# A paged attention kernel: the cache by whole blocks, and an image of the last blocks for new rows

**Trace summary.** The page is one execution under the profiler, slowest core; times in us unless marked ns, Lnnn a source line. Parts: engine busy times, 40 slices in busy tenths (PEclk is TensorE's granted clock), DMA queues, the critical chain, the costliest instruction groups (busy, mean ns, idle before and its releaser), DMA issues.

```text
span 171.7 us, 2578 instructions
## 1 busy us (share of the span) xinstructions
PE 102.1 (59%) x831; PEld 83.4 (49%) x831; DVE 91.6 (53%) x269; ACT 85.3 (50%) x295; POOL 81.6 (48%) x79
## 2 busy tenths in 40 slices
PE   0098883894459675560421011115999999999762
PEld 0076683782247464450210000005978879887641
DVE  4678997640436997613013000002579788797870
ACT  1564943700137885924222000001599999999730
POOL 0457877777747787777777777740000000000000
PEclk9999999567556999999555555555799999999999
DMA  4627952545630101011032131100001000000010
GB/s 127 174 68 196 250 141 77 149 135 147 174 92 18 35 26 37 17 36 38 15 92 67 44 92 47 36 14 0 8 26 34 4 31 11 23 31 6 31 34 31
DMA packets 11843, 11.22 MB, mean 65 GB/s; under 512 B 5064, under 2 KB 10364, under 8 KB 11829
## 3 DMA queue, kind: packets, MB, share of 16 engines
q0 software_dynamic: 3504, 5.99, 12.9%
q1 hardware_dynamic: 7606, 4.58, 10.0%
q10 hardware_dynamic: 720, 0.49, 1.1%
HBM read 12.40 MB, written 2.11 MB: 85 GB/s over the span
## 4 chain that ended last, share of the span: by engine, by line
issue 35%; PE 27%; ACT 13%; DMA 9%; DVE 7%; POOL 3%; another core or an unknown queue 2%; SPq 2%; POOLq 0%; ACTq 0%
PE bank L975 5%; PE bank L1084 4%; ACT qbd L564 4%; PE bank L1137 4%; PE bank L1097 3%; PE bank L1125 3%; POOL KV L413 3%; DMA cond_col<-cond 3%; DVE Pm L878 2%; DMA wsel<-cond_w,cond_col 2%; DVE nmax L868 2%; ACT PT L611 2%; DMA KV<-new_rows,idx_new 2%; PE bank L1063 2%
## 5 line engine op out<-in xcount | busy, mean ns | idle before, releaser
L401 POOL DMA_INDIRECT KV<-kv_rows,idx_cache x32 | 34.7, 1085 | 11.3 <-issue 9.4
L868 DVE TENSOR_REDUCE nmax<-bank 128x2 f32<-128x320 f32 x32 | 15.1, 490 | 44.2 <-PE bank L1084 30.7
L413 POOL DMA_INDIRECT KV<-new_rows,idx_new x32 | 33.8, 1055 | 9.8 <-issue 9.8
L590 ACT ACTIVATE Pm<-bank,nmax 128x160 f32<-128x160 f32 x64 | 24.7, 399 | 15.4 <-issue 10.9
L975 PE MATMUL bank<-wqkv_sb,x1T 128*128 128x128 f32 (+1 forms) x96 | 24.3, 412 | 11.1 <-ACT sq L445 3.4
L975 PEld LDWEIGHTS bank<-wqkv_sb,x1T 128*128 128x128 f32 x96 | 18.8, 255 | 16.1 <-issue 10.6
L1084 PE MATMUL bank<-KT,qbd 128*128 128x160 f32 x128 | 23.8, 309 | 3.6 <-issue 3.6
L1125 PE MATMUL bank<-sq,KV 128*32 128x64 f32 x256 | 9.6, 228 | 24.3 <-issue 24.3
L1084 PEld LDWEIGHTS bank<-KT,qbd 128*128 128x128 f32 x128 | 20.3, 198 | 5.9 <-issue 5.3
L1125 PEld LDWEIGHTS bank<-sq,KV 128*32 128x32 f32 x256 | 7.3, 115 | 27.1 <-issue 26.2
L618 ACT COPY oT<-bank 128x256 f32<-128x256 f32 x8 | 3.0, 380 | 26.3 <-remote 24.7
(11 more groups left out here) (124 smaller groups left out, 178.4 us busy)
## 6 DMA issues: line engine op xcount, KB each, us to landing
x_sb<-x SPq DMA_DIRECT2D x2, 512.0 KB, 6.0
new_rows<-newkv SPq DMA_DIRECT2D x4, 256.0 KB
out<-x SPq DMA_DIRECT2D x8, 128.0 KB, 1.7
wqkv_sb<-w_qkv SPq DMA_DIRECT2D x2, 256.0 KB, 3.0
KV<-kv_rows,idx_cache POOLq DMA_INDIRECT x32
KV<-new_rows,idx_new POOLq DMA_INDIRECT x32
maskR<-mask_band SPq DMA_DIRECT2D x1, 320.0 KB
wo_sb<-w_o SPq DMA_DIRECT2D x1, 256.0 KB
```

What stands on the lines that cost most here:

```text
L401: pool.indirect_dma_start(KV1[:, b, :], None, kv_rows, bass.IndirectOffsetOnAxis(ap=idx_cache[:, b:b + 1], axis=0), bounds_check=NPHYS * B ...
L413: pool.indirect_dma_start(KV1[:, b, :], None, new_rows, bass.IndirectOffsetOnAxis(ap=idx_new[:, b:b + 1], axis=0), bounds_check=ROWS - 1, ...
L590: nc.scalar.activation(Pm[:, q % 2, half, i, :], ps_S[n % 3][:, half, :], ACT.Exp, bias=nmax[:, n, half:half + 1], accum_out=psum_e[:, n, ...
L868: nc.vector.tensor_reduce(nmax[:, n, :], ps_S[n % 3], X, ALU.max, negate=True).then_inc(max_done, 1)
```

**Old kernel.**

| what | before |
|---|---|
| time, median of 3 | 174.49 us (173.56 to 185.66) |
| the profiled execution: its time, its span | 173.56 us, 171.7 us |
| mean granted TensorE clock | 0.821 |
| busy: PE, DVE, ACT, POOL | 102.1, 91.6, 85.3, 81.6 us |
| gathers of cache rows, L401 | 32, 34.7 us on POOL |
| gathers of new rows, L413 and L408 | 32 and 8, 33.8 and 8.7 us on POOL |
| moved by all DMA queues | 11.22 MB in 11843 packets |
| the chain that ended last: issue, PE, ACT | 35%, 27%, 13% of the span |

**Computes.**

```python
x = x + einsum('bct,bcd->bdt', x, weights[cond])
q, k, v = (x @ Wq.T, x @ Wk.T, x @ Wv.T)         # by heads
q, k = rope(rms(q, q_scale), pos), rope(rms(k, k_scale), pos)
slot, off = pos // BLOCK, pos % BLOCK            # pos = kv_len + t
blk = take_along_axis(block_tables, slot, axis=1)
k_blocks = k_blocks.at[blk, :, off, :].set(k)
v_blocks = v_blocks.at[blk, :, off, :].set(v)
k_all, v_all = k_blocks[block_tables], v_blocks[block_tables]
scores = einsum('bghtd,bgsd->bghts', q, k_all) * SCALE
allowed = (kpos <= pos) & (kpos > pos - WINDOW)
p = softmax(where(allowed, scores, -inf))
x = x + (p @ v_all) @ Wo.T
```

**Patch.** A partition now holds one whole block of 16 rows (16 KB) instead of one row. Three indirect transfers read table cells, three read blocks: 2 x 128 blocks of the windows (KVm, 8 blocks for each of 32 batches) and 96 blocks that new rows fall into (KVt, 3 for each batch, the tails). The tails are stored as an image in memory; new rows are scattered into the image, one indirect transfer per tile; then tails, and the window blocks that are also somebody's tail, are fetched again from the image. Which of several new rows wins is worked out per entry (batch and tail block) by two reaches. Values are moved from KVm to one row per partition (V1) by 32 plain transfers; tail values pass through memory into V2. The first product uses 32x32 weights per batch without zeros around them. Attention goes by 16 units of two batches: a row group of TensorE holds one group's queries, the band mask is added on VectorE in the instruction that takes the minimum (queries are negated), GpSimd normalises, and all scores of a unit stand in four banks.

```diff
+KEYS = (MS + EN) * BLOCK
+UNITS = B // 2
...
         def _(pool):
...
-            for q in range(NQ):
-                if CACHE_AHEAD <= q + 1 < NQ:
-                    gather_cache(q + 1)
-                gather_new(q)
+            for h in range(2):
+                pool.indirect_dma_start(blk_i[:, h:h + 1], None, table_cells, pick(idx_table[:, h:h + 1]),
...
+            pool.indirect_dma_start(KVt[0:NE, :], None, cache_blocks, pick(blk_i[0:NE, 2:3]),
...
+            for h in range(2):
+                pool.indirect_dma_start(KVm[:, h, :], None, cache_blocks, pick(blk_i[:, h:h + 1]),
+                                        bounds_check=NPHYS - 1, oob_is_err=False).then_inc(mains_here[h], 16)
+            pool.wait_ge(idx_dest_done, 1)
+            pool.wait_ge(tails_stored, 16)
+            for j in range(NQ):
+                if j % 2 == 0:
+                    pool.wait_ge(newk_done, j // 2 + 1)
+                    pool.wait_ge(newv_done, j // 2 + 1)
+                pool.indirect_dma_start(image_rows, pick(idx_dest[:, j:j + 1]), newkv[:, j, :], None,
+                                        bounds_check=NE * BLOCK - 1, oob_is_err=False).then_inc(new_stored, 16)
+            pool.wait_ge(new_stored, 16 * NQ)
+            pool.wait_ge(idx_rep_done, 1)
+            pool.indirect_dma_start(KVt[0:NE, :], None, tail_image, pick(idx_rep[0:NE, 2:3]),
+                                    bounds_check=NE - 1, oob_is_err=False).then_inc(tails_again, 16)
+            pool.wait_ge(mains_here[0], 16)
+            pool.indirect_dma_start(KVm[:, 0, :], None, tail_image, pick(idx_rep[:, 0:1]),
...
+            for u in range(UNITS):
+                pool.wait_ge(rsum_done, u + 1)
+                nc.gpsimd.tensor_tensor(Pm[:, u % 3, :, 0:WINDOW], Pm[:, u % 3, :, 0:WINDOW],
+                                        inverse.to_broadcast([P, G, WINDOW]), ALU.mult).then_inc(norm_done, 1)
...
+                nc.gpsimd.tensor_tensor(Pt[:, u // 2 % 2, :, u % 2, 0:TAIL], Pm[:, u % 3, :, WINDOW:],
+                                        inverse.to_broadcast([P, G, TAIL]), ALU.mult).then_inc(tail_norm_done, 1)
...
         def _(sp):
...
+            def place_values(q):
+                if q % (NQ // 2) == 0:
+                    sp.wait_ge(mains_here[q // (NQ // 2)], 16)
+                    sp.wait_ge(mains_again[q // (NQ // 2)], 16)
+                for b in range(QB * q, QB * (q + 1)):
+                    at = MS * (b % BH)
+                    sp.dma_start(V1[:, b, :],
+                                 KVm[at:at + MS, b // BH, :].rearrange("s (o f) -> s o f", f=KV)[:, :, G * HD:]
+                                 ).then_inc(values_here[q], 16)
+            sp.wait_ge(tails_again, 16)
+            sp.dma_start(tail_values.rearrange("b (e o) d -> (b e) o d", o=BLOCK),
...
         def _(act):
...
+            def exps(u):
+                for g in range(G):
+                    act.wait_ge(masked_done, G * u + g + 1)
...
+                    nc.scalar.activation(Pm[:, u % 3, g, :], Sm[:, u % 2, g, :], ACT.Exp, scale=-1.0,
+                                         bias=nmax[:, u, g:g + 1], accum_out=esum[:, u, g:g + 1]
+                                         ).then_inc(exp_done, 1)
...
         def _(dve):
...
+            def masked(u):
...
+                for g in range(G):
+                    dve.wait_ge(s_ps[g], u + 1)
+                    nc.vector.tensor_tensor_reduce(
+                        Sm[:, u % 2, g, :], ps_S[g][:, 0:KEYS], mask[:, u, :], q_scale_rows[:, u, g:g + 1], 3e38,
+                        ALU.add, ALU.min,
+                        nmax[:, u, g:g + 1]).then_inc(masked_done, 1)
+            def invert(u):
+                dve.wait_ge(exp_done, G * (u + 1))
+                nc.vector.reciprocal(rsum[:, u, :], esum[:, u, :]).then_inc(rsum_done, 1)
...
+            for n in range(UNITS + 5):
+                if 1 <= n < UNITS + 1:
+                    invert(n - 1)
+                if n >= 6 and n % 2 == 0:
+                    finish_y((n - 6) // 2)
+                if n < UNITS:
+                    masked(n)
+                if 2 <= n < UNITS + 2:
+                    copy_pt1(n - 2)
...
         def _(pe):
...
+            for k in range(NQ // 2):
+                q_columns(k)
...
+            def k_columns(n):
+                o = 4 * (n % 4)
+                for k in range(4):
+                    keys = slice((o + k) * KV, (o + k) * KV + G * HD)
+                    if 4 <= n < 8:
+                        last = nc.tensor.transpose(bank[min(n, 7)][:, NE * k:NE * (k + 1)], KVt[0:NE, keys],
+                                                   ident[0:NE, 0:NE])
+                    else:
+                        last = nc.tensor.transpose(bank[min(n, 7)][:, P * k:P * (k + 1)], KVm[:, n // 8, keys], ident)
+                last.then_inc(kt_ps, 1)
+            pe.wait_ge(mains_here[0], 16)
+            for n in range(8):
...
+                k_columns(n)
+            def scores(u):
+                for par in range(2):
+                    b = 2 * u + par
+                    for g in range(G):
+                        if u >= 1 and par == 0:
+                            pe.wait_ge(masked_done, G * (u - 1) + g + 1)
+                        rows = slice(QUAD * g, QUAD * (g + 1))
+                        last = nc.tensor.matmul(ps_S[g][64 * par:64 * (par + 1), 0:KEYS],
+                                                QT[rows, b, :, :].rearrange("p h t -> p (h t)"), KT[rows, b, :],
+                                                start=True, stop=True, skip_group_check=True)
...
+            for n in range(UNITS + 4):
+                if n < UNITS:
+                    scores(n)
+                if n < 4:
+                    if n == 0:
+                        pe.wait_ge(mains_here[1], 16)
+                        pe.wait_ge(mains_again[1], 16)
...
+                    k_columns(8 + n)
+                if 2 <= n < UNITS + 2:
+                    p_columns(n - 2)
+                if n >= 3 and n % 2 == 1 and n < UNITS + 3:
+                    p_tail_columns((n - 3) // 2)
+                if 3 <= n < UNITS + 3:
+                    values(n - 3)
+                if n >= 4 and n % 2 == 0:
+                    tail_part((n - 4) // 2)
+                if n >= 5 and n % 2 == 1:
+                    output((n - 5) // 2)
```

More of the change, by code:

```diff
@@ L28 @@
 ROWS = B * C
-KEYS = WINDOW + C
-SLOTS = 11
-SQ = -(-SLOTS // QB)
+QUAD = 32
+MS = WINDOW // BLOCK
 EN = 3
[L33 to L40, removed]
+NE = EN * B
+KEYS = (MS + EN) * BLOCK
+TAIL = EN * BLOCK
+BH = P // MS
+UNITS = B // 2
+HALF = 4
+KV = 2 * G * HD
+BROW = BLOCK * KV
+BIG = 8192.0
+MASKED = 1e30
 PI = float(np.float32(np.pi))
@@ L75 @@
     "eps": 1,
-    "key_off": SLOTS * BLOCK,
+    "unit_t": 1,
+    "entry": 1,
+    "three": EN,
+    "eye32": C,
     "ident": P,
-    "blockones": P,
-    "new_off": OFFS * EN,
-    "order": 1,
-}
-FIRST_CONSTS = 9
+    "pick_je": NQ * EN,
+    "same_i": P,
+    "entry_no": NE,
+    "keys": KEYS,
+}
+SPREAD_COLS = 3 * P + P + NQ + B
+LEAD_CONSTS = 4
+FIRST_CONSTS = 15
+SECOND_CONSTS = 19
 def const_slices():
@@ L193, in build @@
+        middle = sb("middle", [P, UNITS])
+        reach = sb("reach", [P, UNITS])
+        mask = sb("mask", [P, UNITS, KEYS], BF16)
+        away = mask[:, :, :].bitcast(F16)
         posf = sb("posf", [P, NQ])
@@ L240, in build @@
[L240 to L258, removed]
@@ new lines, in build @@
+        ps_oT = bank[6][:, 0:2 * P]
+        ps_y = bank[7][:, 0:T]
+        l_kvcol, l_spread, l_condcol, l_cst1, l_cst2, l_cst3, l_wq, l_wkv, l_wo, l_scale = (
+            sem(n) for n in ("l_kvcol", "l_spread", "l_condcol", "l_cst1", "l_cst2", "l_cst3", "l_wq", "l_wkv",
+                             "l_wo", "l_scale"))
+        l_x = [sem(f"l_x{g}") for g in range(2)]
+        wsel_here = sem("wsel_here")
+        wcd_done = sem("wcd_done")
+        slots_done = sem("slots_done")
+        slots_ps = sem("slots_ps")
@@ new lines, in build @@
+        pos_ps = sem("pos_ps")
+        entry_taken = sem("entry_taken")
+        ones_done = sem("ones_done")
+        idx_table_done = sem("idx_table_done")
+        blk_tail_here = sem("blk_tail_here")
+        blk_main_here = sem("blk_main_here")
+        tails_here = sem("tails_here")
+        mains_here = [sem(f"mains_here{h}") for h in range(2)]
+        tails_stored = sem("tails_stored")
+        new_stored = sem("new_stored")
+        tails_again = sem("tails_again")
+        mains_again = [sem(f"mains_again{h}") for h in range(2)]
@@ L283, in build @@
+        values_here = [sem(f"values_here{q}") for q in range(NQ)]
+        tail_values_stored = sem("tail_values_stored")
+        tail_values_here = sem("tail_values_here")
+        dve_own = sem("dve_own")
+        act_own = sem("act_own")
+        away_done = sem("away_done")
+        pos_done = sem("pos_done")
         turns_done = sem("turns_done")
@@ L353, in _ @@
[L353 to L358 removed]
```

(198 more changed lines are left out.)

1163 lines of the change are left out of this document (413 added, 750 removed).

**After the run.** Faster: a run takes 32.2% less time than it did.

The changed kernel takes 118.55 us, median of 12 executions (117.69 to 120.23), against 180.28 us (173.56 to 185.66) of the kernel before in the same comparison: a ratio of 0.678, 95% interval 0.673 to 0.683. The ratio leaves out executions of either kernel that lie more than 1.5% above its fastest, so it is not the quotient of the two medians. The profiled execution took 118.45 us, with a span of 116.6 us and a mean granted clock of 0.925 of TensorE's 2.4 GHz.

What follows compares the result with a forecast made beforehand. It took the end to be set first by GpSimd, then by the attention stage: scores from 74 us, sixteen units 56, drain and last store 9, a span of 139, plus 2 for the time: 141 us, range 129 to 160.

Steps and rivals of the forecast that it cites:

- the plateau from 80 to 117 us: Stretch where GpSimd works 26 us on row gathers and TensorE 8.8 us at half clock; claimed to go.
- 17 transfers in place of 72: GpSimd's indirect transfers: 72 gathers, some 77 us, claimed to become 17 transfers, 18 us.
- Attention itself gets no cheaper: Attention stage: a two-batch unit claimed to take about 3.5 us, 7.0 a quad as before; sixteen units 56 us.
- what stands between two units' exponentials: The inversion and the next unit's first mask addition, claimed to bring 2.5 us of ScalarE to about 3.5 a unit.
- Scores should begin near 74 us: Start of attention, after new keys at 45.75 us, their store, the serial path and 6 us of query work.
- The serial path: Before attention: keys stored in 2.8 us, then last scatter, landing, gather of tails and mains, about 12 us, then transposes.
- 6 us of query work: TensorE's q work, claimed to add 6 us in front of the transposes before the scores.
- the key columns: Before the scores: 8 groups of four transposes and copies, claimed to take about 10 us.
- The drain and last store: End of the kernel after the sixteen attention units, claimed to take about 9 us.
- The rival that would have made the kernel slower: GpSimd's normalisation or mask additions take 6 us a unit: attention grows 40 us, about 181 us; slower given 0.08.

Runs made afterwards that it cites:

- trains of skipped rows and of whole rows: Kernel before without its 32 gathers of new rows, plus 24 unneeded GpSimd transfers, entries mostly out of bounds (171.37 us) or all in bounds (168.65 us).

**Why the prediction had the direction and missed the size.**

The main cause: the kernel before issued a close train of GpSimd transfers, one each 1.30 us, next to its attention. From about 30 us into that train until 4 us behind its last transfer, 82 to 118 us, TensorE, ScalarE and VectorE crawled from instruction to instruction with nothing to wait for: TensorE sent one product each 0.7 to 2.8 us, where 32 of them otherwise take 0.66 us (the crawl, below). The change takes the train away. Leaving out 32 of the 72 gathers alone took the kernel from 178.89 to 137.32 us; putting 24 useless ones back, behind all that is awaited, took it to 171.37 us. With a pause of about 1 us behind each of these 24, TensorE did not crawl and the kernel took 149.0 us; nor did 16 spaced ones bring a crawl into the changed kernel (121.37 us). That the train does it is shown; by what means it holds the other engines up is not. What remains of the gain, 19 us by the medians (137.32 to 118.55) and 13 by the fastest executions (131.07 to 117.69), is for the most part the attention stage itself: in the profiled executions 69.8 us from the first scores to the end in the kernel without those gathers, 52.4 us in the changed one.

The forecast was 141 us, faster, in a range of 129 to 160; 118.55 us lies below it. Point by point:

- That the plateau from 80 to 117 us would go was right, and it is the largest part of the gain. The reason given was wrong: the forecast read it as GpSimd's gathers setting the end, with attention waiting behind them. With the gathers in place and nothing waiting for them the kernel still took 175.84 us. The count of 17 transfers in place of 72 was right; they take about 17 us of GpSimd, 18 were forecast.
- "Attention itself gets no cheaper", 3.5 us a unit, is the step that failed most. Measured were 2.63 us for a unit (two batches) in the steady part, so sixteen units take 42 us and not 56. The forecast added the exponential (0.399 us) and its accumulator read (0.208 us) to 0.62 us, but the two overlap: four exponentials of the changed kernel take 1.81 us in its chain, 0.45 each, at busy times of 0.43 and 0.19. That is 1.8 us where the forecast had 2.5, and it leaves 0.8 us for what stands between two units' exponentials, where the forecast had 1.0. A mean duration is not a step. TensorE's side bears the new unit out: scores and mask took 23.8 + 9.9 us in 32 batches before, the scores by row groups take 12.3 us and the mask none, which leaves TensorE at 97% busy at that pace.
- "Scores should begin near 74 us" missed by 10; they began at 64.18 us. The serial path was sized well up to the landing of the fetched blocks: the first key columns (the transposed keys) came at 58.86 us, where its terms give 57.8. But 6 us of query work, put in front of the key columns, ran beside that wait and was done 4.27 us before it ended, and the key columns took 5.3 us (58.86 to 64.18) where 10 were allowed.
- The drain and last store were put at 9 us; from the end of sixteen units to the end of the span it was 116.6 - 64.2 - 42.1 = 10.3 us. The three misses add up: 9.8 + 13.9 - 1.3 = 22.4 us, the distance from the forecast span of 139 to 116.6 us.
- The rival that would have made the kernel slower did not come: it needed 6 us a unit for normalising or for the mask, but GpSimd normalises a unit in 1.04 + 0.51 us, and each of its four mask additions takes 0.40 us.

How an attentive reading of the page before would have helped: the group of matrix products at L1125 showed 9.6 us busy and 24.3 us idle before them, released by "issue". That is not a wait for another engine, and GpSimd's being busy in the same stretch is no proof that its data is awaited. The timeline settles it, since GpSimd was six quads (of four batches) ahead. The overlap of the exponentials could be read there too: two of them begin 0.38 us apart, though one and its accumulator read last 0.39 and 0.19 us.

```profile
126.97 0.39 ACT L590 ACTIVATE Pm<-bank,nmax 128x160 f32<-128x160 f32 x1
127.26 0.19 ACT L590 ACTIVATION_READ_ACCUMULATOR Pm<-bank,nmax 128x1 f32 x1
127.35 0.38 ACT L590 ACTIVATE Pm<-bank,nmax 128x160 f32<-128x160 f32 x1
```

The Trainium skill, "DMA: Bandwidth & Descriptors", section "Latency and other measured facts", gives a transfer issued by GpSimd about 1 us to its first byte, as GpSimd's overhead of emitting it. The traces agree in size: GpSimd is 1.00 us busy with a transfer. The next one starts 0.30 us later, in the trains of skipped rows and of whole rows alike.

**What to carry to other kernels.**

Idle time that ends in "issue" on several engines at once, next to a long unbroken train of GpSimd transfers, can be a cost of the train and not of its data, as it was here: look at the timeline of the starved engine, and test it by sending the same transfers to a tile that nobody reads. Gather few large units instead of many small ones, or leave room between the transfers when other engines have dense work. When steps of a loop are summed from a profile, take the distance between the starts of successive instructions, not the sum of their durations.

**What the runs showed of the hardware.**

The crawl is not TensorE's alone. In the kernel before it shows a first time from 36 to 45 us, beside the 24 gathers of cache rows: VectorE waits 8.6 us, ScalarE 3.9 us for "issue", and two stores that SyncE issues one behind the other take 7.44 us, most of it a gap between them.

```profile
37.44 7.44 SPq L381 DMA_DIRECT2D new_rows<-newkv  x2
```

Steps between TensorE's instructions in it are near multiples of 0.70 us (105.01, 107.11, 109.92, 111.32), and the granted clock stands at the lower level, 1.2 GHz (0.50 from 90 to 120 us). A short train did not do it: the changed kernel sends its eight scatters one each 1.3 us from 33.8 to 43.9 us, and TensorE is 10.00 us busy in the window from 40 to 50. The kernel without the 32 gathers of new rows sends 16 one behind the other from 57.1 to 79.9 us beside its attention; there single waits for "issue" reach 1.9 us, and all 32 products of the first quad then take 0.66 us. A late refill of code is not what the engines stood for, as far as the trace records it: from 82 to 118 us the DMA view of the kernel before has 1248 packets of GpSimd's queue and none of the instruction queues. How long a train has to be, and what the engines then share with GpSimd's transfers, stays open; no run here separates it. The number of rows moved is not it.

In the run that paused behind each transfer by clearing a tile on GpSimd, 26 of VectorE's 64 scalings took 0.90 to 1.82 us, where 0.28 is usual. The Trainium skill, "SBUF — State Buffer", section "Who interferes with whom", tells of a port pair that those two share: an exclusive lock, held for a whole instruction. The trace agrees in part: each of the 26 scalings ended 0.08 to 0.15 us after a clearing did. But most of them began up to 0.77 us ahead of the clearing, during the transfer before it, and so were held for longer than the 0.97 us that a clearing lasts. Transfers alone did not hold them, with 0.43 us the longest scaling in the kernel before; what the longer hold comes from stays open. By the same section TensorE and ScalarE have ports of their own, so this lock is not the crawl, which stopped them too.
